# Attention with a bias pass in the output product, or with the bias in ScalarE's relu: one Trainium2 core

## The edit

bfc and relu are done by ScalarE in steps 6 to 21 and 24 to 27 of the 15 samples that have statistics, 20 steps instead of nine. The seven steps with a bias pass on TensorE are gone, and with them the tiles `bias16` and `ones`, the two small loads of bfc and the instructions that built these tiles. Steps 22, 23, 28 to 31 and 0 to 5 have the form of two VectorE instructions; step 29 had been ScalarE's. TensorE's program is now one loop of four steps over steps 4 to 507 of the 512, with no nest of loops by sample. ScalarE's and VectorE's programs have no loop over samples: 16 samples are written out, where before a loop's body held two. SyncE and GpSimd keep theirs.

```diff
-FULL = [7, 9, 11, 13, 15, 17, 19]
-SCALAR = [6, 8, 10, 12, 14, 16, 18, 26, 29]
+SCALAR = [*range(6, 22), *range(24, 28)]
...
+        def unrolled(step, sample, last):
+
+            for i in range(-LEAD, 0):
+                step(i, i % 4, 0, i, 0)
+            for s in range(B):
+                sample(s, s % 2, (s + 1) // 2 + 1 if s < B - 1 else None)
+            for i in range(N, last + 1):
+                step(i, i % 4, 0, i - N, B)
...
# TensorE
                         last = product(u_ps[:, w * H:(w + 1) * H],
-                                       ([(bias16[:, :], ones[:, :])] if biased else []) +
                                        [(values[par][:, w * HALVES + b, :], pT[par][:, half, w, :, b, :])
...
-            pe.wait_ge(bias_done, 6)
...
-            samples(pe, lambda i, at, buf, p, s: step(i, at, False), sample, N + 1)
+
+            for i in range(-LEAD, 4):
+                step(i, i % 4)
+            with pe.Fori(4, N - 4, 4) as i:
+                for n in range(4):
+                    step(i + n, n)
+            for i in range(N - 4, N + 2):
+                step(i, i % 4)
# ScalarE
-            samples(act, step, sample, N)
+            unrolled(step, sample, N)
# VectorE
-                    if isinstance(p, int) and p in SCALAR and loads is not None:
+                    if loads is not None and p in SCALAR:
                         wait(dve, scalar_relu_done, s * len(SCALAR) + SCALAR.index(p) + 1)
-                        nc.vector.tensor_tensor(place, place, u_hw, ALU.add).then_inc(y_done, 1)
-                    elif isinstance(p, int) and p in FULL and loads is not None:
-                        nc.vector.scalar_tensor_tensor(place, u_hw, 0.0, place, ALU.max, ALU.add).then_inc(y_done, 1)
                     else:
                         nc.vector.tensor_scalar(u_ps[:, :], u_ps[:, :], b_raw[:, 3:4], 0.0,
                                                 ALU.add, ALU.max).then_inc(relu_done, 1)
                         wait(dve, relu_done, relus(i, p, s, loads))
-                        nc.vector.tensor_tensor(place, place, u_hw, ALU.add).then_inc(y_done, 1)
+                    nc.vector.tensor_tensor(place, place, u_hw, ALU.add).then_inc(y_done, 1)
...
-            samples(dve, step, sample, N + 2)
+            unrolled(step, sample, N + 2)
```

More of the change, by code:

```diff
@@ L100, in build @@
         bq_scaled = sb("bq_scaled", [C, 1])
-        b_row, b_hi, b_lo = sb("b_row", [33, C]), sb("b_hi", [33, C], F16), sb("b_lo", [33, C], F16)
-        bias16, ones = sb("bias16", [128, C], F16), sb("ones", [128, H], F16)
         pieces = sb("pieces", [C, PIECES, 6])
@@ L128, in build @@
         ident_done, wT_in_psum, wT_done = sem("ident_done"), sem("wT_in_psum"), sem("wT_done")
-        row_zero, row_in, bias_done = sem("row_zero"), sem("row_in"), sem("bias_done")
         half_done, bq_done = sem("half_done"), sem("bq_done")
@@ L249, in qkv_passes, with step @@
                 return [(wT_hi[:, m, :], hi), (wT_lo[:, m, :], hi), (wT_hi[:, m, :], lo)]
-            def step(i, at, biased):
+            def step(i, at):
                 par, nxt, after = at % 2, 1 - at % 2, (at + 1) % 4
@@ L388, in _ @@
                 act.dma_start(b_raw[:, n:n + 1], b_dram.rearrange("(c a) -> c a", a=1)).then_inc(params_in, 16)
-            act.wait_ge(row_zero, 1)
-            for row in (0, 32):
-                act.dma_start(b_row[row:row + 1, :], bfc.rearrange("(a c) -> a c", a=1)).then_inc(row_in, 16)
             act.wait_ge(params_in, 8 * 16)
@@ L508, in relus @@
             def relus(i, p, s, loads):
[L510 to L514, removed]
+                passed = sum(n <= p for n in SCALAR) if loads is not None else 0
+                return i + 1 - BEHIND - min(s, B - 1) * len(SCALAR) - passed
             def step(i, at, buf, p, s, measured=(), loads=None, statistic=None):
@@ L585, in sample @@
                         step(base + p, p % 2, buf, p, s, [next(numbers) for _ in range(count)], loads, parts.get(p))
-            nc.vector.memset(b_row[:, :], 0.0).then_inc(row_zero, 1)
-            nc.vector.memset(ones[:, :], 1.0).then_inc(bias_done, 1)
-            nc.vector.memset(bias16[:, :], 0.0).then_inc(bias_done, 1)
             nc.vector.memset(minus_half[:, :], -0.5).then_inc(half_done, 1)
```

## The program it belongs to

```python
# x: (16, 128, 256, 64) = (B, C, H, W), float32; wq, wk, wv, wfc: (128, 128); biases: (128,)
def conv1x1_relu(x, w, b):
    return relu(einsum('oc,bchw->bohw', w, x) + b[None, :, None, None])

n = group_norm(x, G=32)                       # mean and variance over 4 channels, H and W
q, k, v = (conv1x1_relu(n, w, b).transpose(0, 3, 2, 1) for w, b in (wq bq, wk bk, wv bv))
attn = softmax(einsum('bwhc,bwgc->bwhg', q, k) / sqrt(128), axis=-1)
o = einsum('bwhg,bwgc->bwhc', attn, v).transpose(0, 3, 2, 1)
out = x + conv1x1_relu(o, wfc, bfc)
```

## Baseline

| what | before |
|---|---|
| time, median of 3 runs | 3130.59 us (3126.43 to 3131.38) |
| the profiled execution's own time | 3126.57 us |
| its span | 3124.8 us |
| TensorE busy | 3041.1 us, 97% |
| ScalarE busy | 2801.5 us, 90% |
| VectorE busy | 2722.8 us, 87% |
| GpSimd busy | 2786.3 us, 89% |
| DMA queue 1, share of 16 engines | 75.7% |
| chain of waits: TensorE / issue / VectorE / GpSimd / ScalarE | 90% / 3% / 2% / 2% / 2% |
| mean granted TensorE clock | 0.996 |

### Its profile

One profiled execution on the slowest core, in us unless ns is written; L12 is line 12 of the kernel. 1 busy time (PEld: TensorE's weight loads), 2 busy tenths in 40 slices (PEclk: granted clock), 3 DMA queues, 4 the chain that ended last, 5 costly groups with the idle time before them and its releaser, 6 DMA issues.

```text
span 3124.8 us, 72071 instructions
## 1 busy us (share of the span) xinstructions
PE 3041.1 (97%) x19158; PEld 2309.7 (74%) x19158; DVE 2722.8 (87%) x5112; ACT 2801.5 (90%) x6795; POOL 2786.3 (89%) x2599
## 2 busy tenths in 40 slices
PE   5999999999999999999999999999999999999996
PEld 3777777777777777777777777777777777777774
DVE  7988989889898998989989898898988989899885
ACT  5999999899998999989999899998999989999995
POOL 4999999898998999989999899998999999999995
PEclk9999999999999999999999999999999999999998
DMA  7449769497794968949688595985959769496665
GB/s 257 90 88 223 169 149 245 86 243 152 161 234 83 257 136 180 217 95 266 120 199 193 116 264 101 217 178 130 260 92 232 160 149 243 88 254 138 140 150 168
DMA packets 1156545, 540.64 MB, mean 173 GB/s; under 512 B 1090178, under 2 KB 1090692, under 8 KB 1156228
## 3 DMA queue, kind: packets, MB, share of 16 engines
q1 hardware_dynamic: 1155072, 537.03, 75.7%
q10 hardware_dynamic: 1156, 0.27, 0.0%
HBM read 134.48 MB, written 134.22 MB: 86 GB/s over the span
## 4 chain that ended last, share of the span: by engine, by line
PE 90%; issue 3%; DVE 2%; POOL 2%; ACT 2%; DMA 0%; SPq 0%; POOLq 0%; ACTq 0%; DVEq 0%
PE s_ps L260 27%; PE u_ps L244 20%; PE fv_ps L278 13%; PE v_ps L244 10%; PE k_ps L244 10%; PE q_ps L244 10%; ACT probs_w L365 1%; POOL p L414 1%; POOL probs_w L433 1%; DVE u_ps L535 0%; DVE pieces L462 0%; DMA x_sample<-in_x 0%; ACT q L371 0%; DVE fv_lo L555 0%; DVE k L544 0%
## 5 line engine op out<-in xcount | busy, mean ns | idle before, releaser
L414 POOL TENSOR_TENSOR p<-probs_w,p 128x512 f16<-128x512 f32 x1024 | 1172.6, 1161 | 127.7 <-ACT p L334 120.7
L433 POOL TENSOR_TENSOR probs_w<-probs_w,rsum_w 128x512 f32<-128x512 f32 x1024 | 1044.9, 1042 | 127.3 <-DVE rsum_w L506 121.8
L365 ACT ACTIVATE probs_w<-s_ps,negmax_w 128x256 f32<-128x256 f32 x2048 | 939.3, 472 | 58.5 <-DVE negmax_w L522 52.3
L260 PE MATMUL s_ps<-k,q 128*128 128x256 f32 x4096 | 971.6, 380 | 19.7 <-issue 14.1
L522 DVE TENSOR_REDUCE negmax_w<-s_ps 128x2 f32<-128x512 f32 x1024 | 705.5, 691 | 284.8 <-PE s_ps L260 281.4
L260 PEld LDWEIGHTS s_ps<-k,q 128*128 128x128 f32 x4096 | 738.3, 190 | 111.7 <-issue 15.6
L244 PE MATMUL u_ps<-pT,fv_hi 128*128 128x256 f16 x4096 | 765.8, 273 | 5.2 <-DMA pT<-p 3.0
L334 ACT ACTIVATE p<-probs_w 128x512 f16<-128x512 f32 x1024 | 630.0, 628 | 114.8 <-POOL probs_w L433 95.8
L428 POOL TENSOR_TENSOR x_lo<-xn,x_hi 128x512 f16<-128x512 f32 x512 | 595.5, 1163 | 7.5 <-ACT x_hi L358 7.3
L278 PEld LDWEIGHTS fv_ps<-wT,v 128*128 128x128 f32 x4096 | 537.7, 192 | 73.4
L244 PE MATMUL u_ps<-pT,fv_lo 128*128 128x256 f16 x2048 | 558.2, 273 | 0.0
(11 more groups left out here) (61 smaller groups left out, 3389.3 us busy)
## 6 DMA issues: line engine op xcount, KB each, us to landing
x_sample<-in_x SPq DMA_DIRECT2D x256, 512.0 KB, 4.8
out_x<-x_sample SPq DMA_DIRECT2D x256, 512.0 KB, 3.4
pT<-p SPq DMA_TRANSPOSE x1024, 3.2
w_raw<-in_L_conv_wq ACTq DMA_DIRECT2D x1, 64.0 KB, 4.3
w_raw<-in_L_conv_wk ACTq DMA_DIRECT2D x1, 64.0 KB, 5.5
w_raw<-in_L_conv_wv ACTq DMA_DIRECT2D x1, 64.0 KB, 7.4
w_raw<-in_L_conv_wfc ACTq DMA_DIRECT2D x1, 64.0 KB, 8.5
b_row<-in_L_conv_bfc ACTq DMA_DIRECT2D x2, 0.5 KB
```

Source lines behind the costliest of these rows:

```text
L260: last = nc.tensor.matmul(s_ps[w][:, a * H:(a + 1) * H], q32[:, w, a * 128:(a + 1) * 128], k32[:, w, :], start=True, stop=True)
L365: last = nc.scalar.activation(probs[par][w][:, a, :], s_ps[w][:, a * H:(a + 1) * H], ACT.Exp, bias=negmax[w][:, a:a + 1], accum_out=sums[w ...
L414: nc.gpsimd.tensor_tensor(p16[par][:, 1, w, :, :], probs[par][w][:, :, :], p16[par][:, 0, w, :, :], ALU.subtract).then_inc(p_lo_done, 1)
L433: nc.gpsimd.tensor_tensor(probs[par][w][:, :, :], probs[par][w][:, :, :], rsum[w][:, :].rearrange("p (a o) -> p a o", o=1).to_broadcast([1 ...
```

## Measured

The edit saved 1.4% of the run time.

The kernel after takes 3085.48 us (median of four runs, 3084.92 to 3087.7), the kernel before in the same comparison 3130.99 us (3126.43 to 3133.06): 45.5 us less, a ratio of 0.9858 with a 95% interval of 0.9841 to 0.9875. It is faster, by 2.6 times what was forecast, and outside the stated range.

What follows compares the result with a forecast made beforehand. TensorE was taken to bound the kernel where the change acts. From 3130.6 us, minus 22 for the bias passes, minus 1 for tiles and loop changes, plus 6 for ScalarE's relus, came about 3113 us, range 3100 to 3143.

Steps and rivals of the forecast that it cites:

- What bounds the kernel: In steps 6 to 19 TensorE was said to be busy without a gap, ScalarE for 79.5 of 85.5 us.
- The bias passes, 22 us: On TensorE's path, 210 passes in 105 steps, at 0.21 us a step, were to give back 22 us.
- Fewer loop changes may add 1 or 2 us: Fewer loop changes, together with bias tiles no longer built at the start, might give a further 1 or 2 us.
- the bias tiles no longer built at the start: At the kernel's start, tiles not built, together with fewer loop changes, might give 1 or 2 us.
- The relus on ScalarE, a charge of 6 us: 165 added relus make ScalarE equal to TensorE; lateness mostly hidden, charged 0.02 us a step for 300 steps, 6 us.
- The strongest way to end slower: Odd-step relus delay the second probability half; TensorE waits for pT, 0.2 us in 240 steps, 48 us, giving 3155 us.

## Looking back

### Why the prediction was wrong

The forecast was 3113 us (3100 to 3143); the kernel took 3085.5 us. The direction was right, the gain 45.5 us instead of 17.6.

**What bounds the kernel: right.** TensorE was taken as the bound and still is: it is busy for all of 11.74 us in a pair of steps with a relu each.

**The bias passes, 22 us: right.** They were sized as 105 steps x 0.21 us, from how much further apart two of ScalarE's instructions lie when TensorE has the two passes between them. The kernel before with only the passes left out took 3108.9 us against 3129.4 us, 20.5 us less. The 273 ns that the profile gives one pass would have made 57 us, since passes overlap.

**"Fewer loop changes may add 1 or 2 us": this is the step that failed.** The change of loops gave 21.5 us, nearly half of the gain: with all old loops put back on the kernel after it took 3107.0 us instead of 3085.5. Before, TensorE, ScalarE and VectorE each had a loop with two samples in its body, which jumps back six times. At each jump TensorE stood still for 2.2 to 2.5 us with no semaphore to wait for (14.1 us in the trace of before, none of it after), and after some of them (one of six in the trace of before, three of six in the trace with all old loops put back) the granted clock fell to its lower level, 1.2 GHz, for a few microseconds. In one such case, with TensorE's old loop put back alone, eight score matmuls took 3.51 us instead of 1.89. With TensorE's old loops alone put back the time was 3105.3 us, 19.8 us more than after; with ScalarE's and VectorE's alone 3091.5 us, 6.0 us more. The two are not to be added up (they would make 25.8), as the engines jump at the same place and their idle times lie over each other: at the first jump of the kernel before TensorE is idle from 608.69 to 611.17 us and ScalarE from 608.56 to 611.62 us.

What a jump costs hangs on the length of the code that it goes back over: with 72 steps in TensorE's body instead of four, and no nest, the kernel took 3111.3 us with six idle times of up to 3.0 us; with the four steps in a nest of two loops it took 3085.9 us. The cause is that the code at the target is fetched again. The packets of the queue that brings TensorE's instructions were 91 before, 4 after, 169 with 72 steps in the body, and 4 in the short nest. One packet of 16,384 bytes starts within 0.6 us of the beginning of each idle time at a long jump, and in all 30 of them, in five traces, TensorE started again 1.63 to 1.76 us after its end, while the idle times themselves ranged from 2.14 to 3.04 us. What fills those 1.7 us no run shows. The Trainium skill, "Runtime: NRT & Kernel Launch", section "Instruction fetch mechanics", says that a taken branch to code outside the stretch that the engine holds must wait for a fetch of it by DMA. The traces agree: long bodies show the idle time and the packet (six times 2.14 to 3.04 us with 72 steps), and the body of four steps shows neither. The same section of the Trainium skill adds that kernels prefer to be written out in full for this reason; here the short loop on TensorE left nothing for that to gain that shows, since its jumps have no idle time.

The numbers for this step were in the profile of before: on its page the row of the score matmul, the fourth largest group, ends in "19.7 <-issue 14.1", and in the list of waits ScalarE waits for "issue" ahead of p for 16.9 us. They were passed over; TensorE's total of 97% busy looks as if nothing but its work was left. The 14.1 us could be read there. The share of the clock could not: TensorE was busy 5.2 us longer with all old loops put back, for the same instructions.

The other half of that step, the bias tiles no longer built at the start, gave nothing that shows: TensorE's two long waits at the start make 34.7 us before and 34.9 us after.

**The relus on ScalarE, a charge of 6 us: the mechanism was right and the size too large.** It was said that ScalarE, with 5.89 us of work in a step of 5.88, would hide its lateness in the waits that it had. It does: two steps with a relu each take 11.74 us, twice TensorE's pace, one of the two waits ahead of the relu is gone, and ScalarE is busy for 11.46 us of the two steps, 5.73 us a step and not 5.89. The kernel with the relus moved and the old loops took 3107.0 us, the one with only the passes left out 3108.9 us, with overlapping runs. The charge should have been zero.

**The strongest way to end slower did not happen.** TensorE was to wait for pT because the second probability half comes later. Its wait for pT is 3.0 us in the whole run, as before, although the DMA share in the pair of steps shown is 1.12.

The account: 20.5 us for the passes, 2.0 us between the two kernels that differ in the relus (not told apart from nothing), 21.5 us for the loops make 44.0 us of the 45.5 us measured. The runs being from different comparisons, a microsecond or two between them means nothing.

### What to carry to other kernels

An idle row that ends in "issue" on the bounding engine, with a count that equals the jumps back of a loop (one less than its rounds), is likely such a jump, and here it was worth at least its time (14.1 us in the row, 21.5 us with the clock and the other engines' jumps); look for it even where the engine is busy for 97%. Keep the body of the bounding engine's loop short (four steps here, with 126 rounds, at no cost that shows) or write the program out, as ScalarE's and VectorE's are here, whose idle times at the jumps are gone; a long body was the worst of the three. An engine that is nearly full can take work off the bounding one at no cost, as long as its work in a step is no more than that engine's and its results are wanted later.

### What the runs showed that was not expected

- A jump back over 72 steps of TensorE's code left it idle for 2.1 to 3.0 us; a jump back over four steps did not show. ScalarE and VectorE showed 2.1 to 3.1 us at their own jumps over two samples of code.
- The idle time at a long jump of TensorE ends with the fetch: in 30 of 30 it ended 1.63 to 1.76 us after the end of a packet of 16,384 bytes on TensorE's instruction queue. The other packets of that queue, most of its 91 in the kernel before, came without an idle time like these.
- After an idle time of TensorE at a jump its granted clock fell in some places (0.67 over 4 us) and not in others (1.00 at the first jump of the kernel before, after 2.48 us). The length of the idle time did not decide it: eight score matmuls took 3.40 us after an idle time of 2.14 us (72 steps in the body), and 1.97 us, near the 1.89 us of full clock, after one of 2.96 us (TensorE's old loop put back alone).
- The times with long jumps were also less steady, if only by a few runs each: the kernels whose TensorE makes the six long jumps spread over 3 to 9 us in their runs (before, in seven runs: 3127.1 to 3135.6; 72 steps in the body, in four: 3106.2 to 3115.4), the two whose TensorE, ScalarE and VectorE make none over 3 us or less (3084.9 to 3087.7 and 3085.2 to 3086.4). The mean granted clock goes with it (72 steps in the body: 0.995 in the run of 3106.2 us, 0.993 in that of 3115.4 us). That the clock makes the whole difference was not shown, since only one execution of each was profiled.
